# Projection phase as a software pipeline over three token blocks, squares summed on VectorE

## The chip, the cores and the metric

The kernel runs on the 8 cores of one Trainium2 chip. Each core computes two of the 16 batch rows, with no exchange between cores. The metric is the time of one execution in device microseconds on the slowest core. A core has TensorE (PE, matmuls; its weight loads are listed as PEld), VectorE (DVE), ScalarE (ACT), GpSimd (POOL) and SyncE (SP, which issues the DMAs here). Engines run their own instructions in order and wait for one another through semaphores.

## The reference

For x of 16 x 1024 x 256, with xn the layer norm of x:

```python
ct_q = xn @ Wd_q + bd_q                        # 256 -> 128
q = heads(ct_q @ Wu_q + bu_q) + heads(rope(ct_q @ Wq_r + bq_r))
ct_kv = xn @ Wd_kv + bd_kv
k = heads(ct_kv @ Wu_k + bu_k) + heads(rope(xn @ Wk_r + bk_r))
v = heads(ct_kv @ Wu_v + bu_v)
s = softmax(q k^T / sqrt(16 + 128 + 128)) v @ Wo + bo      # 16 heads of 16
h = gelu(rmsnorm(xn) @ ternary(w_up).T)        # 256 -> 1024
g = silu(rmsnorm(h) @ ternary(w_down).T)       # 1024 -> 256
out = x + s * g
```

`ternary(w)` is sign(w) where |w| exceeds half its mean absolute value, else 0.

## The kernel before, in words

`build_program` has two phases. `project` (line 288) makes q, k, v and the gate g for the core's 2048 tokens in N = 4 blocks of BT = 512 tokens; two blocks make a batch row. `attend` follows, with a barrier between them, and is untouched.

All tiles of `project` are laid out with channels on the 128 partitions and tokens along a row, after xn (f32) and y (xn scaled for the hidden layer, split into two f16 parts) have been transposed on TensorE. For a block n the work is:

- VectorE: statistics of the layer norm, `factors`, `normalise` (xn and y, line 759); GpSimd takes the roots (`roots`, line 930). ScalarE makes the upper f16 part of y, VectorE the lower (`lower_part`, line 776).
- TensorE: transposes of xn and y (lines 463, 476); ct for q and for k, v; products for q and k, those to be rotated by angles ("angles") and the others ("rest"), and v, all in f32 and all by `products` (line 490, matmul at 496).
- Hidden layer: eight up products (f16, four matmuls each). For each f of eight ScalarE does gelu, square into a ring of SQ_RING = 3 tiles, and the upper f16 part (lines 654 to 663); VectorE the lower part (`split`, line 788, the row is 791), GpSimd adds the squares in `sq_sum` (`add_squares`, line 936, the row is 943). Then the down products, 64 matmuls, all at the end of the block, the sum of squares over channels by matmul ("ss", line 589), the root of its mean (GpSimd, line 961), its reciprocal (VectorE, lines 859 to 870), and the gates, silu on ScalarE (line 682), with a table load before and after.
- q and k: VectorE multiplies with cos and sin (`products_with_angles`, line 800), GpSimd combines (`rotate`, line 945), VectorE adds the rest (line 836) and finds the largest size (`sizes`, line 883). ScalarE makes the high f16 halves (line 673), GpSimd the low ones (line 969). VectorE makes the diagonal keys `k_diag` (line 877). SyncE stores full values and both halves and, after block 1, loads the stacks of batch row 0 for attention.
- Sampled products: for batch row 0, eight pairs of matmuls with `k_diag` give sampled scores, whose maxima VectorE takes (`sampled_products`, line 171, and `sampled_maxima`, line 183). They run within block n = 2, all in the one PSUM bank `shared`, each waiting for the maxima of the one before.

The order of every engine's instructions is written out by hand in `body(b, n, hf, first)` for each engine; the seven PSUM banks are dealt in turn by the list `USES`, and `wait_for_bank` makes TensorE wait for the reader of a bank's previous user. Blocks overlap only in that the layer norm and transposes of n + 1 are done within block n. Ahead of the first block stand the loads, the rounding of both weight matrices to ternary f16 (VectorE, lines 915 and 756; GpSimd tests the second, line 984) and the layer norm of block 0.

## Time and profile before

| what | us |
| --- | --- |
| median of 3 runs | 454.09 (449.98, 454.09, 454.14) |
| the profiled execution | 451.81 |
| its span on core 1, the slowest core; all cores | 450.0; 443.9 to 450.0 |
| first exp of attention on core 1 | 181.26 |
| mean granted TensorE clock, core 1; cores 0 to 3, 4 to 7 (medians) | 0.947; 0.952, 0.966 |
| busy: TensorE, VectorE, ScalarE, GpSimd | 386.4, 204.5, 337.1, 115.3 |

The span runs from the first to the last instruction of a core. In the rows, "busy" is the time in which an engine has at least one instruction at work, so overlapping records aren't counted twice; a group's mean is the mean length of single records, and successive records of VectorE or ScalarE overlap by some hundredths of a microsecond. "idle before <-X" is idle time of the engine ahead of an instruction, and what ended it. A granted clock of 1.00 is 2.4 GHz and 0.50 is 1.2 GHz; a figure between them is a mean over a stretch.

### The profile page before, as it was taken

How to read it: one execution, taken by the hardware profiler on the slowest of the kernel's cores; microseconds unless marked ns; L12 is line 12 of the kernel's file. 1: busy time of each engine (PE TensorE's matmuls, PEld its weight loads, DVE VectorE, ACT ScalarE, POOL GpSimd, SP SyncE). 2: the span in 40 equal slices, each digit the busy share in tenths (PEclk: the TensorE clock that was granted, in tenths of full speed). 3: DMA queues.
4: the chain of work that ended last, by engine and by line, in shares of the span. 5: the costliest groups of instructions: out<-in, count | busy, mean ns of one | idle time of the engine just before them, and what ended most of it. 6: DMA issues, size and time to landing. Idle time of an engine off the chain costs nothing.

```text
span 450.0 us, 6287 instructions; the slowest of 8 cores (443.9 to 450.0 us)
## 1 busy us (share of the span) xinstructions
PE 386.4 (86%) x2366; PEld 140.4 (31%) x2366; DVE 204.5 (45%) x353; ACT 337.1 (75%) x421; POOL 115.3 (26%) x77
## 2 busy tenths in 40 slices
PE   7867899988678998999888888888899998888790
PEld 6423664563147446211111111111122221111260
DVE  5649979969775494221000007204512220076731
ACT  1664297737261973899999999999998889999700
POOL 4148654835354375000000000070000000006111
PEclk9688889899699989999999999999999999999996
DMA  6930143142653407200301403505200123032001
GB/s 206 231 98 1 47 119 70 56 109 63 138 110 84 109 1 187 47 1 0 51 0 29 92 0 69 144 5 115 71 2 23 48 54 64 1 85 71 29 27 54
DMA packets 24149, 30.50 MB, mean 68 GB/s; under 512 B 5072, under 2 KB 17168, under 8 KB 24112
## 3 DMA queue, kind: packets, MB, share of 16 engines
q1 hardware_dynamic: 24112, 30.04, 27.6%
q8 instruction: 20, 0.33, 0.3%
q14 instruction: 17, 0.14, 0.1%
HBM read 15.50 MB, written 10.55 MB: 58 GB/s over the span
## 4 chain that ended last, share of the span: by engine, by line
ACT 27%; PE 21%; issue 5%; DVE 5%; DVEq 0%
ACT probs L1391 27%; PE sums L1261 12%; PE scores L1295 4%; PE shared L1270 2%; DVE raw L1414 2%; DVE den_s L1436 2%; PE shared L179 1%; PE scores L1332 1%; PE scores L1331 0%; PE sums L1301 0%; DVE o L1439 0%; PE scores L1364 0%; PE sums L1270 0%; DVE den_max L1432 0%; PE scores L1349 0%
## 5 line engine op out<-in xcount | busy, mean ns | idle before, releaser
L1391 ACT ACTIVATE probs<-scores 128x1024 f32<-128x1024 f32 x256 | 236.5, 1150 | 11.8 <-PE scores L1295 11.4
L1261 PE MATMUL sums<-probs,v_ones 128*32 128x512 f32 x1024 | 136.4, 604 | 25.3 <-ACT probs L1391 19.3
L1295 PE MATMUL scores<-stack_q,stack_k 49*128 49x512 f16 x512 | 77.7, 381 | 2.1 <-PEq L240 2.1
L1414 DVE COPY raw<-sums 128x512 f32<-128x512 f32 x16 | 11.1, 692 | 125.5 <-PE sums L1261 125.5
L1567 POOL TENSOR_TENSOR gated_bias<-gate_s,bo_s 128x1024 f32<-128x1024 f32 x4 | 9.6, 2389 | 222.8 <-DMA x_r<-in_x 222.4
L1261 PEld LDWEIGHTS sums<-probs,v_ones 128*32 128x32 f32 x1024 | 20.6, 107 | 87.0 <-ACT probs L1391 81.9
L1295 PEld LDWEIGHTS scores<-stack_q,stack_k 49*128 49x128 f16 x512 | 14.7, 94 | 104.3 <-ACT probs L1391 93.4
L943 POOL TENSOR_TENSOR sq_sum<-sq_sum,sq 128x512 f32<-128x512 f32 x28 | 37.6, 1344 | 18.8 <-ACT sq L662 17.6
L496 PE MATMUL bank<-xT,pack 128*128 128x512 f32 x64 | 35.0, 691 | 5.7 <-DVE xT L786 2.9
L654 ACT ACTIVATE bank<-bank 128x512 f32<-128x512 f32 x32 | 19.1, 597 | 23.3 <-PE bank L496 23.2
L496 PE MATMUL bank<-wdn_t,h_parts 128*128 128x256 f16 x256 | 32.1, 289 | 1.8 <-DVE h_parts L791 1.8
L496 PE MATMUL bank<-yT,wup_t 128*128 128x512 f16 x128 | 33.1, 411 | 0.2
L496 PEld LDWEIGHTS bank<-wdn_t,h_parts 128*128 128x128 f16 x256 | 26.3, 104 | 7.5 <-DVE wdn_t L756 2.2
L1436 DVE RECIPROCAL den_s<-den_s 128x256 f32<-128x256 f32 (+1 forms) x16 | 28.0, 1752 | 0.6
L791 DVE TENSOR_TENSOR h_parts<-bank,h_parts 128x512 f16<-128x512 f32 x32 | 21.3, 684 | 14.7 <-ACT h_parts L663 14.5
L496 PE MATMUL bank<-ct,pack 128*128 128x512 f32 x48 | 25.3, 659 | 0.2 <-ACT ct L641 0.2
L682 ACT ACTIVATE gate_s<-bank,ms_r 128x256 f32<-128x256 f32 x16 | 6.2, 469 | 23.6 <-DVE ms_r L870 23.6
L186 DVE TENSOR_REDUCE maxima<-shared 128x16 f32<-128x512 f32 x16 | 11.0, 687 | 21.9 <-PE shared L179 21.9
L496 PEld LDWEIGHTS bank<-xT,pack 128*128 128x128 f32 x64 | 13.5, 221 | 22.2 <-issue 15.6
L496 PEld LDWEIGHTS bank<-yT,wup_t 128*128 128x128 f16 x128 | 13.1, 104 | 21.8 <-issue 9.9
L662 ACT ACTIVATE sq<-bank 128x512 f32<-128x512 f32 x28 | 16.7, 598 | 2.6 <-POOL sq_sum L943 1.8
L663 ACT CAST h_parts<-bank 128x512 f16<-128x512 f32 x32 | 18.5, 579 | 0.0
(125 smaller groups left out, 380.6 us busy)
## 6 DMA issues: line engine op xcount, KB each, us to landing
stack_q<-q_halves SPq DMA_DIRECT2D x48, 64.0 KB, 2.2
stack_k<-k_halves SPq DMA_DIRECT2D x48, 64.0 KB, 2.3
q_full<-rot_q SPq DMA_DIRECT2D x4, 512.0 KB, 4.4
k_full<-rot_k SPq DMA_DIRECT2D x4, 512.0 KB, 6.7
x_r<-in_x SPq DMA_DIRECT2D x4, 512.0 KB, 4.3
out<-x_r SPq DMA_DIRECT2D x8, 256.0 KB, 2.2
den_s<-raw SPq DMA_DIRECT2D x28, 64.0 KB, 2.3
o<-raw SPq DMA_DIRECT2D x28, 64.0 KB, 2.3
```

The source lines that it names most:

```text
L186: nc.vector.tensor_reduce(self.maxima[:, b, :, qt], region.rearrange("p (h s) -> p h s", h=H), AX.X, ALU.max).then_inc(self.max_free, 1)
L496: last = nc.tensor.matmul(bank[u % BANKS][:, at:at + width], w, m, start=(j == 0), stop=(j == len(pairs) - 1))
L654: nc.scalar.activation(hidden, hidden, ACT.Gelu).then_inc(gelu_done, 1)
L662: nc.scalar.activation(sq[:, f % SQ_RING], hidden, ACT.Square).then_inc(sq_ready, 1)
L663: nc.scalar.copy(h_parts[:, 0, f], hidden).then_inc(hhi_ready, 1)
L791: nc.vector.tensor_tensor(h_parts[:, 1, f], bank[use("up", f) % BANKS][:], h_parts[:, 0, f], ALU.subtract).then_inc(rd["up"], 1)
L943: nc.gpsimd.tensor_tensor(sq_sum[:], sq_sum[:], sq[:, f % SQ_RING], ALU.add).then_inc(sum_step, 1)
L1261: last = nc.tensor.matmul(sums[32 * j:32 * j + 32], v_ones[:, b, s % KT, g * GH + j], probs[:, s % 2, j], start=(s % KT == 0), stop=(s % K ...
L1295: mm = nc.tensor.matmul(scores[:, slot(G, s, i), r], sc.stack["k"][rows, g, col, s % KT * P:(s % KT + 1) * P], sc.stack["q"][rows, g, col, ...
L1391: nc.scalar.activation(probs[:, n % 2, 2 * i:2 * i + 2], scores[:, (2 * n + i) % RING], ACT.Exp, scale=SCORE_SCALE).then_inc(exp_done, 1)
L1414: nc.vector.tensor_copy(raw[:, G % 2, half * BT:(half + 1) * BT], sums[:]).then_inc(evacuated, 1)
L1436: nc.vector.reciprocal(den[rows, k, at], den[rows, k, at]).then_inc(rden_ready, 1)
```

## The change

Loads, `project`'s order on all five engines and its banks are rewritten; the arithmetic stays.

- Blocks are pipelined: the hidden layer of block m runs in eight slots (f = 0 to 7) together with ct, q, k, v of n = m + 1 and the layer norm and transposes of m + 2. Block 0's q, k, v are done ahead of the first slot. In the last slots (m = 3) stand the sampled products and maxima of batch row 0, in two banks in turn.
- The down products are cut by f: `down(m, f)` adds the part of f to two PSUM banks kept for it (5, 6), four slots late, so that the last four parts of m run in the slots of m + 1, and the gates of m there after slot 3. Up products turn over three banks (0 to 2), all others over two (3, 4).
- Squares are added by VectorE right behind each lower half, GpSimd has none. The diagonal keys move from VectorE to GpSimd. The second half of yT is read by VectorE, the first by ScalarE (both before). The test for negative entries of the second weight matrix moves from GpSimd to VectorE.
- The load of the first weight matrix moves behind those of the projections' weights, of half of cos and sin and of buv, and the other halves are loaded last; the first weights' raw values lie in `h_parts`. Stores have a semaphore for each part (full, high, low).

```diff
+    HIDDEN = [0, 1, 2]
+    PAIR = [3, 4]
+    DOWN = [5, 6]
...
     @block.tensor
+        def down(m, f):
+            if m == 0 and f == 0:
+                pe.wait_ge(rd["xT"], 4)
+                pe.wait_ge(ternary, 4)
+            if m and f == 0:
+                pe.wait_ge(rd["down"], NT * m)
+            pe.wait_ge(rd["up"], KF * m + f + 1)
+            for t in range(NT):
+                out = bank[DOWN[t // 2]][:, t % 2 * D:(t % 2 + 1) * D]
                 for i in range(2):
+                    last = nc.tensor.matmul(out, h_parts[:, i, f, t * P:(t + 1) * P], c["wdn"][:, f],
+                                            start=(f == 0 and i == 0 and t % 2 == 0), stop=(f == KF - 1 and i == 1),
+                                            skip_group_check=True)
+            last.then_inc(mm["down"], 1)
...
+        def slots_with_projections(m):
+            n = m + 1
+            up(m, 0)
+            if m == 0:
+                transpose_xn(1)
+            compress(n, 0)
+            if m:
+                down(m - 1, 4)
+            compress(n, 1)
+            up(m, 1)
+            q_angles(n, 0)
+            if m:
+                down(m - 1, 5)
+            q_angles(n, 1)
+            if m:
+                sum_of_squares(m - 1)
+            up(m, 2)
+            k_angles(n, 0)
+            if m:
+                down(m - 1, 6)
+            k_angles(n, 1)
+            up(m, 3)
+            transpose_y(n, 0)
+            if m:
+                down(m - 1, 7)
+            transpose_y(n, 1)
+            up(m, 4)
+            q_rest(n, 0)
+            q_rest(n, 1)
+            down(m, 0)
+            up(m, 5)
+            k_rest(n, 0)
+            down(m, 1)
+            k_rest(n, 1)
+            up(m, 6)
             if n + 1 < N:
+                transpose_xn(n + 1)
+            down(m, 2)
+            up(m, 7)
+            values(n, 0)
+            down(m, 3)
+            values(n, 1)
+        def last_slots(m):
+            for f in range(LAG):
+                up(m, f)
+                sampled(2 * f)
+                down(m - 1, f + LAG)
+                sampled(2 * f + 1)
+                if f == 1:
+                    sum_of_squares(m - 1)
+            for f in range(LAG, KF):
+                up(m, f)
+                for g in {4: (0, 1), 5: (2, 3), 6: (4,), 7: (5, 6)}[f]:
+                    down(m, g)
+            down(m, KF - 1)
+            sum_of_squares(m)
...
         pe.wait_ge(filled, 1)
...
+        transpose_xn(0)
+        pe.wait_ge(loaded["early_loaded"], 16)
+        compress(0, 0)
+        compress(0, 1)
+        pe.wait_ge(loaded["pack_loaded"], 16)
+        q_angles(0, 0)
+        q_angles(0, 1)
         total_sizes(0)
+        k_angles(0, 0)
+        k_angles(0, 1)
+        transpose_y(0, 0)
+        transpose_y(0, 1)
...
+        values(0, 0)
+        values(0, 1)
+        total_sizes(1)
...
     @block.scalar
+        def slots(m):
+            n = m + 1
+            projecting = n < N
+            hidden(m, 0)
+            if projecting:
+                read_ct(n, 0)
+                read_ct(n, 1)
+            hidden(m, 1)
+            if m == 0:
+                upper_part(1)
+            hidden(m, 2)
+            hidden(m, 3)
+            if projecting:
+                read_first_yT(n)
+            if m:
+                want_table(ACT.Silu, 2 * m)
+                gates(m - 1)
+                want_table(ACT.Gelu, 2 * m + 1)
+            hidden(m, 4)
+            hidden(m, 5)
+            if projecting:
+                upper_heads(n, 0)
+            hidden(m, 6)
+            if n + 1 < N:
+                upper_part(n + 1)
+            if projecting:
+                upper_heads(n, 1)
+            hidden(m, 7)
...
     @block.vector
+        def lower_hidden(m, f):
+
+            dve.wait_ge(hhi_ready, KF * m + f + 1)
+            nc.vector.tensor_tensor(h_parts[:, 1, f], region("up", m, f), h_parts[:, 0, f], ALU.subtract
                                     ).then_inc(rd["up"], 1)
...
+            if f:
+
+                dve.wait_ge(sq_ready, KF * m + f + 1)
+                if f > 1:
+                    dve.wait_ge(sum_step, (KF - 1) * m + f - 1)
+                total = sq_sum[:, m % 2]
+                nc.vector.tensor_tensor(total, total, sq[:, ((KF - 1) * m + f - 1) % SQ_RING], ALU.add
+                                        ).then_inc(sum_step, 1)
...
+        def slots_with_projections(m):
+            n = m + 1
+            normalising = n + 1 < N
+            if normalising:
+                statistics(n + 1)
+                variances(n + 1)
+            lower_hidden(m, 0)
+            with_angles(n, 0)
+            lower_hidden(m, 1)
+            with_angles(n, 1)
+            if m:
+                mean_square(m - 1)
+            if m == 0:
+                lower_part(1)
+            with_angles(n, 2)
+            lower_hidden(m, 2)
+            with_angles(n, 3)
+            read_second_yT(n)
+            if m:
+                gate_scale(m - 1)
+            if normalising:
+                factors(n + 1)
+            lower_hidden(m, 3)
+            if normalising:
+                normalise(n + 1)
+            with_rest(n, 4)
+            lower_hidden(m, 4)
+            with_rest(n, 5)
+            with_rest(n, 6)
+            lower_hidden(m, 5)
+            with_rest(n, 7)
+            if normalising:
+                scale_for_hidden(n + 1)
+            largest(n, 0)
+            if normalising:
+                read_xT(n + 1, 0)
+            lower_hidden(m, 6)
+            if normalising:
+                read_xT(n + 1, 1)
+            largest(n, 1)
+            read_values(n, 0)
+            lower_hidden(m, 7)
+            read_values(n, 1)
+            if normalising:
                 lower_part(n + 1)
...
     @block.gpsimd
+        def slots(m):
+            n = m + 1
+            projecting = n < N
+            if n + 1 < N:
+                roots(n + 1)
+            if m:
+                root_of_mean(m - 1)
+            if projecting:
+                rotate(n, 0)
+            if projecting:
+                rotate(n, 1)
+            if projecting:
+                lower_heads(n, 0)
+            if projecting:
+                lower_heads(n, 1)
+            if projecting:
+                diagonal_keys(n)
```

VectorE's order in the head: layer norm of 0, angles 0 and 1 of q, test of the first weights, angles of k, rounding, angles of k, second yT, statistics of 1, rest of q and k with `factors(1)`, `normalise(1)`, v, test of the second weights, xT of 1, rounding, y of 1, largest sizes, and then slot 0. On ScalarE the sum of sizes of the first weights follows both reads of ct, on TensorE its total follows q's angle products.

## Rows read from the trace of the kernel before

**Rows 1.** Windows by stage, core 1: window, its us, each engine's busy us, granted clock, DMA

```profile
0.00:28.70 28.70, 19.75 (x88) 13.30 (x88) 12.74 (x40) 11.75 (x14) 7.09 (x8) 0.88 0.76 209
28.70:67.40 38.70, 34.23 (x153) 20.05 (x154) 34.86 (x60) 22.99 (x40) 27.30 (x16) 0.84 0.18 49
67.40:103.00 35.60, 34.11 (x166) 19.24 (x164) 31.12 (x57) 23.09 (x40) 20.55 (x16) 0.92 0.32 74
103.00:150.20 47.20, 38.04 (x182) 20.40 (x181) 34.75 (x57) 23.51 (x41) 19.96 (x15) 0.89 0.51 110
150.20:181.30 31.10, 29.04 (x140) 16.64 (x138) 18.68 (x33) 19.34 (x35) 18.89 (x14) 0.91 0.32 83
181.30:450.00 268.70, 231.28 (x1644) 50.80 (x1642) 72.40 (x109) 236.41 (x256) 21.54 (x10) 0.99 0.19 45
```

**Rows 2.** Timeline of ScalarE in the third block: start us, us, [idle before <-releaser]

```profile
118.84 0.58 ACT L654 ACTIVATE bank<-bank 128x512 f32<-128x512 f32 x1 [9.35 <-PE bank L496]
```

**Rows 3.** Timeline, end of the projections and first exp

```profile
173.58 0.16 DVE L859 TENSOR_SCALAR ms_mean<-bank 128x4 f32<-128x4 f32 x1 [4.70 <-PE bank L589]
...
174.45 1.02 POOL L961 TENSOR_TENSOR ms_rms<-ms_mean,halfs 128x4 f32<-128x4 f32 x1
...
175.92 1.57 ACT L682 ACTIVATE gate_s<-bank,ms_r 128x256 f32<-128x256 f32 x4 [5.96 <-DVE ms_r L870]
177.50 1.28 ACT L628 ACT_TABLE_LOAD   x1
...
181.26 3.06 ACT L1391 ACTIVATE probs<-scores 128x1024 f32<-128x1024 f32 x3 [2.26 <-PE scores L1295]
```

**Rows 4.** VectorE's groups in the projections (busy us, mean ns); then two lines' own (ns min/median/max)

```profile
L791 DVE TENSOR_TENSOR h_parts<-bank,h_parts 128x512 f16<-128x512 f32 x32 | 21.3, 684 | 14.7 <-ACT h_parts L663 14.5
...
L719 DVE BATCH_NORM_STATS2 stats<-x_s 128x6 f32<-128x256 f32 x16 | 5.7, 413 | 2.5 <-DMA x_s<-in_x 2.4
...
L887 DVE TENSOR_REDUCE qk_max<-rot_q 128x1 f32<-128x1024 f32 x4 | 4.8, 1204 | 0.0
...
L756 DVE SCALAR_TENSOR_TENSOR wup_t<-raw_wup,limit,gate_s 128x2048 f16<-128x2048 f32 x1 | 2.3, 2343 | 0.0
...
L915 DVE TENSOR_SCALAR gate_s<-raw_wup,minus_limit 128x2048 f32<-128x2048 f32 x1 | 1.3, 1287 | 0.0
...
L779 DVE TENSOR_TENSOR y_parts<-y,y_parts x4: 1205/1220/1631, 14.5 to 135.5; 128x1024 f16<-128x1024 f32 x4
...
L877 DVE TENSOR_TENSOR k_diag<-high_k,blocks x4: 1002/1740/2458, 66.6 to 178.0; 128x512 f16<-128x512 f16 x4
```

**Rows 5.** Timeline of VectorE and GpSimd where they run side by side

```profile
54.38 1.37 DVE L766 TENSOR_SCALAR xn<-x_s,mean_var,ln_rstd 128x256 f32<-128x256 f32 x4
...
71.37 2.32 DVE L766 TENSOR_SCALAR xn<-x_s,mean_var,ln_rstd 128x256 f32<-128x256 f32 x4
...
82.30 2.68 POOL L943 TENSOR_TENSOR sq_sum<-sq_sum,sq 128x512 f32<-128x512 f32 x2
...
82.32 1.87 DVE L791 TENSOR_TENSOR h_parts<-bank,h_parts 128x512 f16<-128x512 f32 x3
...
94.60 2.13 POOL L969 TENSOR_TENSOR low_q<-rot_q,q_rows 128x1024 f16<-128x1024 f32 x1
...
94.66 2.10 DVE L865 TENSOR_SCALAR ms_rmse<-ms_rms 128x4 f32<-128x4 f32 x1 [1.13 <-POOL ms_rms L961]
```

**Rows 6.** Timeline of TensorE: first ct product; up and f32 products of the fourth block

```profile
13.56 3.75 PE L496 MATMUL bank<-xT,pack 128*128 128x512 f32 x4 [0.52 <-ACT xT L700]
...
149.10 3.63 PE L496 MATMUL bank<-yT,wup_t 128*128 128x512 f16 x16
...
154.28 3.68 PE L496 MATMUL bank<-xT,pack 128*128 128x512 f32 x8
```

**Rows 7.** DMA issues of the head: KB each, median us from issue to landing

```profile
raw_wup<-in_wup SPq DMA_DIRECT2D x1, 1024.0 KB, 7.8
```

**Rows 8.** ScalarE's group of gelus in the projections

```profile
L654 ACT ACTIVATE bank<-bank 128x512 f32<-128x512 f32 x32 | 19.1, 597 | 23.3 <-PE bank L496 23.2
```

More of the change, by code:

```diff
@@ L333, in project @@
     unused = sb("unused", [1, 2 * N + 1])
+    blocks = sb("blocks", [P, H])
     def high(name, b, tokens):
@@ new lines, in project, with region @@
+    turn = 0
+    for m in range(N):
+        for f in range(KF):
+            order.append((("up", m, f), HIDDEN[(KF * m + f) % len(HIDDEN)]))
+            for u in pair_uses(m, f):
+                order.append((u, PAIR[turn % 2]))
+                turn += 1
+    order.append((("ss", N - 1, 0), PAIR[turn % 2]))
+    bank_of, user_before = {}, {}
+    latest = {}
+    for u, i in order:
+        bank_of[u], user_before[u] = i, latest.get(i)
+        latest[i] = u
+    def region(*u):
+        return bank[bank_of[u]][:]
@@ L461, in _, with claim @@
+        stores(1)
+        for part in ("high", "low"):
+            sp.wait_ge(stored[part], 32 * HB)
+        sc.load_unit_rows(sp)
+        for g in range(NG):
+            sc.load_group(sp, 0, g)
+        stores(2)
+        stores(3)
+        sc.store_shifts(sp, sp.wait_ge, 0)
+        for g in range(NG):
+            sc.load_shifts(sp, sp.wait_ge, 0, g)
+        for part in ("full", "high", "low"):
+            sp.wait_ge(stored[part], 32 * N)
     @block.tensor
     def _(pe):
-        def transpose_xn(m, n, first):
-            u = use("xT")
+        def claim(kind, n, i):
+            if user_before[kind, n, i]:
+                pe.wait_ge(*read_value(*user_before[kind, n, i]))
+            return region(kind, n, i)
@@ L490, in products @@
-        def products(n, first, kind, i, pairs, width=BT, at=0, done=True, wait=True, signal=None):
-            u = use(kind, 1 - i if kind == "down" else i)
-            if wait:
-                wait_for_bank(pe, u, n, first)
-            for j, (w, m) in enumerate(pairs):
-                last = nc.tensor.matmul(bank[u % BANKS][:, at:at + width], w, m, start=(j == 0),
-                                        stop=(j == len(pairs) - 1))
-            if done:
-                last.then_inc(mm[signal or kind], 1)
@@ L501, in compress, with transpose_y, products @@
-        def compress(n, first, i):
+        def transpose_y(n, k):
+            pe.wait_ge(ylo_ready, n + 1)
+            out = claim(f"yT{k}", n, 0).bitcast(F16).rearrange("p (a t) -> p a t", a=2)
+            for i in range(2):
+                for t in range(NT):
+                    last = nc.tensor.transpose(out[:, i, t * P:(t + 1) * P], y_parts[:, i, t, k * P:(k + 1) * P],
+                                               c["eye16"][:])
+            last.then_inc(mm["yT"], 1)
+        def products(out, pairs, signal):
+            for j, (w, m) in enumerate(pairs):
+                last = nc.tensor.matmul(out, w, m, start=(j == 0), stop=(j == len(pairs) - 1))
+            if signal is not None:
+                last.then_inc(signal, 1)
@@ new lines, in last_slots @@
+        def last_slots(m):
[12 more added lines that the diff above has]
+            sum_of_squares(m)
+            for i in range(WARM_PRODUCTS):
+                nc.tensor.matmul(shared[:], c["wup"][:, 0, 0:P], c["wup"][:, 1, 0:BT], start=True, stop=True)
@@ L705, in _, with statistics @@
         read_ct(0, 0)
-        read_yT(0)
+        read_ct(0, 1)
+        sum_sizes(0, "wup")
+        read_first_yT(0)
+        upper_heads(0, 0)
         sum_sizes(1, "wdn")
-        each_block(act, body)
+        upper_heads(0, 1)
+        act.wait_ge(ternary, 2)
+        for m in range(N):
+            slots(m)
+        want_table(ACT.Silu, 1)
+        gates(N - 1)
+        want_table(ACT.Exp, 2 * N)
     @block.vector
     def _(dve):
-        def statistics(m, buf, loads):
-            if loads:
-                dve.wait_ge(x_loaded[buf], 16 * loads)
+        def statistics(n):
+            if n:
+                dve.wait_ge(x_loaded[n % 2], 16 * ((n + 1) // 2))
+                dve.wait_ge(y_ready, n)
```

738 lines of the change are left out of this document (331 added, 407 removed).

## The prediction, made before the change was run

> **What bounds the kernel now.** I read the windows by stage first [rows 1], cut where a block's lower halves end and the next begin. The span of 450.0 us has two parts: projections up to 181.3, attention behind it. In attention ScalarE is busy 236.4 of 268.7 us; the change touches nothing there. In the projections there are a head of 28.7 us and four blocks of 38.7, 35.6, 47.2 and 31.1 us. In the steady second block VectorE is busy 31.12 of 35.6 us and TensorE 34.11 at a mean granted clock of 0.92: two engines are nearly full, ScalarE (23.1) and GpSimd (20.6) are not. A reader should see that overlapping blocks can win little there, as overlap removes idle time and VectorE has 4.5 us of it.
>
> The third block is 11.6 us longer than the second with much the same work. Its rows show why: the sampled products share one bank, each waits for VectorE's maxima of the last, and the up products are queued behind them, so ScalarE sits 9.35 us before its next gelu [rows 2].
>
> The end of the projections is a chain: mean of squares at 173.58, root, factor, gates at 175.92, a table load, barrier, and the first exp at 181.26 [rows 3]: 7.7 us.
>
> **What VectorE does in a steady block afterwards.** I start from its busy 31.1 us in the second block [rows 1] and price each edit.
> - Diagonal keys go to GpSimd: they took 2.4 us beside GpSimd's work and 1.0 alone (1740 is a mean of the two) [rows 4]. Minus 2.4.
> - Three stalls inside busy records go, as GpSimd no longer adds squares there: the xn scaling took 2.32 against 1.37 us, the y scaling the same, and ms_rmse, four elements a partition, 2.10 (it ended when GpSimd's low_q of 94.60 ended) [rows 5]. Minus 3.7 (0.9, 0.9, and 1.9 if 0.2 is its own). What is left is 25.0.
> - Seven additions of squares, 128x512 f32, both inputs in SBUF. VectorE does no such thing before. The nearest row is the lower part of y, 1024 elements with two SBUF inputs in 1.22 us [rows 4], so 0.6 each and 4.2 us. Below: 0.5 each (k_diag in f16 alone, 1.0 for 512, speaks against less); above: GpSimd's end of 1.3 each would be 9.1.
> - The second yT copy, 1024 f16 from PSUM: a 512 copy or sum takes 0.60 (0.68 less the 0.08 by which records overlap) [rows 4], so 1.1; it lies between 0.6 (if f16 goes by pairs) and 1.2 (the lower part of y).
> The work is 30.3 us. TensorE's own, at full clock, is hardly less: an up product of 16 matmuls runs 3.63 us, an f32 product of 8 passes 3.68 [rows 6], thus 0.22 us and 0.43 us a matmul; 32 up (6.9), 64 down at half that (7.0), ct 3.4, angles and rest of q and k 8.6, v, sums and transposes 4.4: 30.3 us.
>
> **Where VectorE stands still.** The order is written out, and I follow one block with a time on each instruction.
> - Squares against GpSimd. Addition 5 comes right after the second half of q is ready; ScalarE's high half (1.0) ends then, and GpSimd starts low_q (2.13 us) 0.2 us before the addition. Addition 6 meets low_k in the same way. Trace: an instruction of two SBUF inputs, or a scaling SBUF to SBUF, that starts just behind a GpSimd instruction lasts until that one ends (2.10 beside low_q; y_parts 1.63 against 1.22; k_diag 2.46), while the lower halves, which read PSUM and one SBUF tile, keep their 0.6 beside a GpSimd addition (three in 1.87) [rows 4, 5]. So 1.9 and 2.0 us a block. If it never happens, 0; if low, diagonal keys and rotations all meet one, 6.
> - The first k product needs the bank that q's second product left, since the product of sums takes a turn between; VectorE reads that bank and asks for k at once: 4 passes of 0.43 plus the signal, 1.9.
> - The second yT half stands on TensorE behind a down part and needs the bank of k's last angles: 1.5.
> - Gelu 4 stands behind the gates (1.6) and a table load with its first use (1.5) on ScalarE [rows 3] after VectorE's scale for them, while VectorE has xn and one sum to do: 0.7.
> That is 8.0 us, and the block takes 38.3, against 35.6 before. A slower clock adds to the second and third item only.
>
> [...]
>
> **The five parts.**
> - Head: 51.4 us until VectorE reaches the first slot. Block 0 now has its q, k, v before any hidden part, and VectorE reads nearly all of it; the first ct product started at 13.56 behind ScalarE's sum of 1.9 us, which is now later, so near 11.7; of its passes and those of the second some run at the halved clock (1.2 GHz; four in 3.75 us [rows 6]), and both end near 16; q's angle products are read by 21. The total of wup's sizes is queued ahead of k's products, and ScalarE sums (1.9) only behind both ct reads (18.2); the load itself, which landed after 7.8 us at a front place [rows 7], is moved behind pack2, half the angles and buv, near 17 to 18. So limits at 21, test 1.3, k's angles, rounding 2.3 [rows 4], end 29.3 with the last of k's angles. Then VectorE has in one row: yT 1.1, statistics 2.0 (four of 0.35 and their small ones), q and k rest 2.6, factors 0.9, xn 1.3, v 1.4, test of wdn 1.3, xT 1.2, rounding 2.3, y 1.3, largest 2.2 = 17.6, and about 4.5 of standing behind low_q, low_k and the diagonal keys. 29.3 + 17.6 + 4.5 = 51.4. Bounds: 47 (no standing) to 55 (all at halved clock). TensorE and ScalarE run ahead by three hidden parts and then wait for its lower half, so hiding nothing more.
> - Slots with m = 0: no sums, no gates, so 1.9 and 0.7 fall away, but rotation of k meets factors: 36.9.
> - m = 1: 38.3.
> - m = 2: no third layer norm, y, xT: 7.9 us less work, 22.4. Waits 1.9, 1.5, 2.0 and 1.4, and gelu 4 is now late by 2.9: 32.1. TensorE needs 28.5.
> - Last: ScalarE reaches gate and table work at 9 us, gelu 4 at 13.6, four hidden parts at 1.6 each (gelu, square, cast of 0.6 less their overlap [rows 8]) to 20, lower half, down and sums to 22.4, then 7.0 of the end chain (7.7 less the 0.7 that the root waited for low_k until 174.45) [rows 3]: 29.4, and 29.3 with what the first slot has ahead. The sampled maxima fit beside it: the 11.6 us of the third block are gone, and the stores of block 2, behind SyncE's stack loads of batch 0 now, are asked for only a block later.
> Sum: 51.4 + 36.9 + 38.3 + 32.1 + 29.3 = 188.0 against 181.3. So +6.7 us. The profiled run is 451.81 (span 450.0 and 1.8 around it), which would be 458.5; the median shown is 454.09, 0.5% above, and I put the forecast at 460.
>
> **Rivals.**
> - VectorE keeps its work and loses the waits. Place: additions 5 and 6, and the head. If ScalarE's high halves come so that low_q and low_k run beside lower halves and PSUM reads, and TensorE is a product ahead, slots take 31, 31 and 28.5 (TensorE's own), the head 49, the end 27: 166.5, or 15 us less: 439. For it: the third block's 11.6 us do go, and 49 us of the 181.3 have VectorE idle. Against: additions and halves follow the same event. The change breaks even when the 8.0 of waits in a steady block and their like fall by 2.2 us in each of the three. Chance of over 1% faster: 0.30.
> - About half of the waits come: 454. Chance 0.22.
> - TensorE becomes the bound. It is denser; in blocks before it was granted 0.84 to 0.92. At 0.81 its 30.3 become 37.4, and with products and reads in alternation 41, 41 and 38 a block: 13 us beyond the forecast, 472. For it: the third bank turn makes it wait for readers. Against: attention is as dense at 0.99. This is the upper part of slower.
> - The change does not do what it says, since VectorE only starts with the first hidden block at 51 instead of 36: this is in the head above, not apart.
>
> **Numbers.** The likeliest is the forecast (0.48 with the TensorE case, slower by over 1%, which is about what a measurement of this kernel can tell from none), 460; its own range 455 to 468. Same 0.22, faster 0.30. The range reaches from 441, near the first rival, to 471, near the third.
>
> **What would show it.** VectorE's first lower half near 51 us; blocks of 37, 38 and 32 us; additions of 0.6 to 0.7 us with two in seven near 2; TensorE idle 7 us a block in waits for VectorE's reads; first exp near 188. Wrong if the first exp comes before 181, if no addition is over 1 us, or if VectorE shows idle time over 6 us in a steady slot block.

## The result, and the profile after

The changed kernel takes 462.36 us (median of ten executions, 459.39 to 483.07) against 453.04 (449.98 to 454.14) before: a ratio of 1.0207, interval 1.0174 to 1.024. It is slower by about 2%. The forecast was 460; as a difference it was some 6 us over the 454.09 shown, and 9.3 were measured. Single executions in which one half of the chip ran at a lower clock are left out of the ratios, but not of the medians.

The profiled execution took 459.73 us; its slowest core, 5, has a span of 456.6. The windows of the changed kernel, cut where VectorE begins a slot block (those of before are [rows 1]): the head, the slots of m = 0, 1, 2, the last slots, attention. Columns are the window, its us, busy us of TensorE, its weight loads, VectorE, ScalarE and GpSimd, then granted clock and DMA.

```profile
0.00:49.30 49.30, 36.29 (x122) 21.86 (x123) 36.28 (x79) 14.34 (x19) 19.59 (x15) 0.83 0.56 169
49.30:84.40 35.10, 28.05 (x128) 14.88 (x127) 33.95 (x62) 19.06 (x31) 13.92 (x8) 0.95 0.26 73
84.40:123.20 38.80, 32.49 (x166) 17.91 (x166) 33.03 (x64) 22.69 (x38) 14.14 (x9) 1.00 0.56 134
123.20:156.40 33.20, 29.28 (x155) 16.54 (x153) 23.22 (x38) 20.96 (x36) 12.22 (x8) 1.00 0.25 63
156.40:186.20 29.80, 23.27 (x158) 15.03 (x158) 16.48 (x35) 20.35 (x38) 2.02 (x2) 0.97 0.02 4
186.20:456.60 270.40, 233.84 (x1644) 51.35 (x1642) 72.43 (x108) 236.46 (x256) 21.54 (x10) 0.98 0.19 45
```

What to see: the projections end at 186.2 instead of 181.3. Add VectorE's column over the five windows of each kernel. Before [rows 1] it is 132.2 busy and 49.1 idle; after it is 143.0 busy and 43.2 idle. The change took 5.9 us of VectorE's idle time away and put 10.8 us of busy time in; the 10.8 are a balance of the work given, the work taken, and the time in which its instructions stood beside GpSimd. Both profiles are of one core each; the median over all eight cores of the first exp is 179.8 before and 185.9 after (+6.1), and of what lies behind it 268.3 and 269.4 (+1.1). These two medians, 185.9 and 269.4, are what every experiment below is compared with (experiments on the kernel before: with 179.8 and 268.3). They add up to 7.2 us; the remaining 2.1 of the 9.3 lie in how far each kernel's other executions are from its profiled one, and no trace shows them. TensorE was granted 1.00 in the second and third slot block, where the second and third block before had 0.92 and 0.89.

The group of the additions, VectorE, changed kernel up to 186 us: count, busy us, mean ns, idle before.

```profile
L906 DVE TENSOR_TENSOR sq_sum<-sq_sum,sq 128x512 f32<-128x512 f32 x28 | 24.0, 857 | 0.0
```

The median of these records is 682 ns, but their mean 857: 28 times 0.175 is 4.9 us in which additions stood behind something. Four records make it up: 1.08 us at 58.79, 2.53 at 76.61, 2.53 at 115.38 and 1.50 at 154.39. The timeline of VectorE and GpSimd shows behind what:

```profile
70.57 0.68 DVE L906 TENSOR_TENSOR sq_sum<-sq_sum,sq 128x512 f32<-128x512 f32 x1
70.69 2.56 POOL L1106 TENSOR_TENSOR low_q<-rot_q,q_rows 128x1024 f16<-128x1024 f32 x1 [6.93 <-ACT q_rows L718]
71.83 2.54 DVE L875 TENSOR_SCALAR y<-x_s,mean_var,ln_c 128x256 f32<-128x256 f32 x4
...
76.47 2.12 POOL L1106 TENSOR_TENSOR low_k<-rot_k,high_k 128x1024 f16<-128x1024 f32 x1 [3.22 <-ACT high_k L718]
76.61 2.53 DVE L906 TENSOR_TENSOR sq_sum<-sq_sum,sq 128x512 f32<-128x512 f32 x1
...
94.18 0.75 DVE L920 SCALAR_TENSOR_TENSOR rot_k<-bank,pack,cos_s 128x512 f32<-128x512 f32 x1 [2.11 <-PE bank L499]
...
99.31 0.69 DVE L892 COPY yT<-bank 128x1024 f16<-128x1024 f16 x1 [1.20 <-PE bank L493]
...
106.21 0.69 DVE L898 TENSOR_TENSOR h_parts<-bank,h_parts 128x512 f16<-128x512 f32 x1 [1.27 <-ACT h_parts L749]
...
126.85 0.75 DVE L920 SCALAR_TENSOR_TENSOR rot_q<-bank,pack,cos_s 128x512 f32<-128x512 f32 x1 [2.96 <-PE bank L499]
...
144.98 0.69 DVE L898 TENSOR_TENSOR h_parts<-bank,h_parts 128x512 f16<-128x512 f32 x1 [3.46 <-ACT h_parts L749]
```

Addition 6 starts 0.14 us behind low_k and lasts 2.53 us. Addition 5 (70.57) comes first and keeps its 0.68; then it is GpSimd's low_q that lasts 2.56, where it took 2.13 before [rows 5], and the four scalings of y behind it stand, 2.54 us against 1.37. The other rows are VectorE's waits: the first of k's angles, the second half of yT, gelu 4's part behind the gates, and one more, the first of q's angles.

The end of the phase: the gates, the first products of attention and its first exps, changed kernel.

```profile
182.02 1.57 ACT L727 ACTIVATE gate_s<-bank,ms_r 128x256 f32<-128x256 f32 x4 [2.84 <-DVE ms_r L965]
...
185.54 1.04 PE L1460 MATMUL scores<-stack_q,stack_k 49*128 49x512 f16 x4 [3.51 <-PEq L229]
186.19 1.94 ACT L1556 ACTIVATE probs<-scores 128x1024 f32<-128x1024 f32 x2 [1.09 <-PE scores L1460]
186.51 2.07 PE L1466 MATMUL sums<-gate_s,v_ones 128*128 128x512 f32 x2
...
190.02 1.02 ACT L1556 ACTIVATE probs<-scores 128x1024 f32<-128x1024 f32 x1 [1.89 <-PE scores L1460]
```

and the same two products before:

```profile
180.83 0.61 PE L1295 MATMUL scores<-stack_q,stack_k 49*128 49x512 f16 x4 [2.06 <-PEq L240]
...
181.37 1.12 PE L1301 MATMUL sums<-gate_s,v_ones 128*128 128x512 f32 x2
```

Now TensorE comes to attention after 3.51 us of nothing, not 2.06, and its products take nearly twice as long (1.04 against 0.61, 2.07 against 1.12): the halved clock, 1.2 GHz (granted clock 0.50 from 185.5 to 190 us, where the kernel before has 1.00 at the same products). ScalarE then waits 1.89 us between its first exps. Attention itself was not touched; experiment 8 tests whether this is its +1.1 us.

### The profile page after: what moved, and what is told of

It reads as the page before. It is cut to its first block, busy times and chain, and to the rows that moved or that the text cites. A ratio compares the mean times of both kernels' runs of the same rounds, so it can differ in the third digit from the quotient of the medians.

```text
span 456.6 us, 6332 instructions; the slowest of 8 cores (452.9 to 456.6 us)
## 1 busy us (share of the span) xinstructions
PE 383.2 (84%) x2366; PEld 137.6 (30%) x2366; DVE 215.4 (47%) x382; ACT 333.9 (73%) x416; POOL 83.4 (18%) x52
## 4 chain that ended last, share of the span: by engine, by line
ACT 27%; PE 21%; issue 5%; DVE 5%; DVEq 0%
ACT probs L1556 27%; PE sums L1426 12%; PE scores L1460 4%; PE shared L1435 2%; DVE raw L1579 2%; DVE den_s L1601 2%; PE sums L1466 1%; PE shared L168 1%; PE scores L1497 1%; PE scores L1496 0%; DVE o L1604 0%; PE scores L1529 0%; PE sums L1435 0%; DVE den_max L1597 0%; PE scores L1514 0%
## 5 line engine op out<-in xcount | busy, mean ns | idle before, releaser
L1426 PE MATMUL sums<-probs,v_ones 128*32 128x512 f32 x1024 | 136.4, 604 | 25.3 <-ACT probs L1556 19.3
L499 PE MATMUL bank<-xT,pack 128*128 128x512 f32 x64 | 34.0, 667 | 6.0 <-DVE xT L887 2.5
L499 PE MATMUL bank<-yT,wup_t 128*128 128x512 f16 x128 | 34.6, 394 | 0.0
L563 PEld LDWEIGHTS bank<-wdn_t,h_parts 128*128 128x128 f16 x256 | 24.6, 98 | 17.6 <-ACT gate_s L727 6.2
L906 DVE TENSOR_TENSOR sq_sum<-sq_sum,sq 128x512 f32<-128x512 f32 x28 | 24.0, 857 | 0.0
L499 PEld LDWEIGHTS bank<-xT,pack 128*128 128x128 f32 x64 | 12.5, 212 | 21.1 <-issue 13.4
L175 DVE TENSOR_REDUCE maxima<-shared 128x16 f32<-128x512 f32 x8 | 5.5, 693 | 24.6 <-PE shared L168 24.6
L1649 DVE TENSOR_TENSOR gated<-shared,gate_s 128x256 f32<-128x256 f32 x10 | 4.2, 424 | 27.0 <-PE shared L1435 27.0
```

The lines of the kernel that those rows point to most:

```text
L499: last = nc.tensor.matmul(out, w, m, start=(j == 0), stop=(j == len(pairs) - 1))
L563: last = nc.tensor.matmul(out, h_parts[:, i, f, t * P:(t + 1) * P], c["wdn"][:, f], start=(f == 0 and i == 0 and t % 2 == 0), stop=(f == K ...
L906: nc.vector.tensor_tensor(total, total, sq[:, ((KF - 1) * m + f - 1) % SQ_RING], ALU.add).then_inc(sum_step, 1)
L1426: last = nc.tensor.matmul(sums[32 * j:32 * j + 32], v_ones[:, b, s % KT, g * GH + j], probs[:, s % 2, j], start=(s % KT == 0), stop=(s % K ...
```

## The experiments

The theory: VectorE sets the length of a slot block, through the squares, through what stands beside GpSimd, and through waits for TensorE's two alternating banks. The rivals: TensorE sets it, or the pipeline's order costs time by itself whoever adds the squares. "First exp" and "rest" are the medians described above, each from one profiled execution. Experiments 9 and 12 are one kernel profiled twice, with first exps of 177.8 and 179.4 and rests of 267.4 and 267.6, so a difference of 1 to 2 us in the first exp alone shows little. Each ratio is to the kernel before on the same chip, where its median was 455.77 (experiments 1 to 4), 456.73 (5 to 8), 461.15 (9 to 11) and 460.17 (12); ratios are not compared between chips.

**1. The squares back on GpSimd.** `squares_on_gpsimd`:

```diff
@@ vector, lower_hidden(m, f)
-                nc.vector.tensor_tensor(total, total, sq[:, ((KF - 1) * m + f - 1) % SQ_RING], ALU.add
-                                        ).then_inc(sum_step, 1)
@@ gpsimd, slots(m)
+            add_squares(1)
             if m:
                 root_of_mean(m - 1)
...
+            add_squares(2)
             if projecting:
                 rotate(n, 1)
+            add_squares(3, 4, 5)
             if projecting:
                 lower_heads(n, 0)
+            add_squares(6)
             if projecting:
                 lower_heads(n, 1)
+            add_squares(7)
```

> The changed kernel with its 28 additions of squares back on GpSimd, the rest kept. If VectorE's own row of work sets the slots: each block with projections loses 4.2 us of additions and the one that stands behind low_k (1.9), and gets back some standing of its scalings behind GpSimd's additions (up to 1.3 each, two a block): 2 to 4 us a block shorter, first exp near 178 instead of 186.2, about 454. If GpSimd becomes the late one (its busy time in a block goes from 14 to 23 us of 38, and the rotations and low halves stand behind additions): no gain or slower, 462 or more, with VectorE idle before the rest of q and k.

Measured: 456.9 us, ratio 1.0119 (1.0078 to 1.016); first exp 182.4, rest 269.8. The first branch had expected 178 and 454; about half of its gain came. The squares on VectorE cost 3.5 us of the 6.1, less than their own time of 16.8 (28 at a pitch of 0.60), because waits take much of the place. VectorE's waits of this kernel up to 190 us (total, times, longest):

```profile
DVE h_parts L898 <- ACT h_parts L749: 15.6, 7, 4.3
DVE rot_q L912 <- PE bank L499: 10.2, 3, 5.1
```

and of the changed kernel:

```profile
DVE h_parts L898 <- ACT h_parts L749: 10.5, 7, 3.6
DVE rot_q L920 <- PE bank L499: 8.4, 3, 4.5
```

With 16.8 us less to do, VectorE waits 6.9 us more in these two rows alone. It still ends 2.6 us after the kernel before, so the squares are not the whole loss.

**2. The sums of squares out of the alternating banks.** `sums_in_shared_bank`:

```diff
...
-                [("qk", n, 0), ("qk", n, 1)] + [("ss", m - 1, 0)] * (m > 0),
+                [("qk", n, 0), ("qk", n, 1)],
...
 def region(*u):
+        if u[0] == "ss" and u[1] < N - 1:
+            return shared[:]
...
```

> The changed kernel with the products of the sums of squares of blocks 0 to 2 in the bank `shared` instead of taking a turn of the two banks. If k's first product waits for that turn, VectorE's idle time of 2.11 before k's first angles goes in the slots of m = 1 and 2: 3.5 to 4.2 us less, about 458.5. If TensorE would have been late there anyway (its down part and up product stand before it): under 1 us.

Measured: 460.08, ratio 1.0182 (1.0131 to 1.0232); first exp 184.9, 1.0 less and not the 3.5 to 4.2 expected; a difference so small is not shown by one profile. The wait for k's angles, second slot block, in this kernel:

```profile
95.00 0.75 DVE L926 SCALAR_TENSOR_TENSOR rot_k<-bank,pack,cos_s 128x512 f32<-128x512 f32 x1 [1.12 <-PE bank L505]
```

It is 1.12 us where it was 2.11, and the same in the third slot block. That much the record shows: the bank was only part of the wait. TensorE has an up product (1.02 us) and the k product (1.88) to do there anyway, and reaches VectorE's need 1.1 us late without any bank wait. This expectation took the whole wait for the bank's.

**3. The largest sizes of q ahead of the scaling of y.** `largest_before_scaling`: a reduction of 1.21 us then lies beside low_q, and the scalings come when GpSimd is done:

```diff
             with_rest(n, 7)
+            largest(n, 0)
             if normalising:
                 scale_for_hidden(n + 1)
-            largest(n, 0)
```

> The changed kernel with the search for the largest size of q ahead of the scaling of y instead of behind it, for m = 0 and 1; same instructions. If the scaling (2.54 us against 1.37) and the sixth addition of squares (2.53 against 0.68) are long because GpSimd's low_q and low_k run just then: the scaling falls to 1.4 to 1.6, the addition to 0.68, perhaps the seventh meets the diagonal keys (1.3): 1.5 to 3 us a block, 3 to 6 in all, about 458. If they are long for what they read, as f32 from SBUF, and not for GpSimd: no change in either record, and none in the time.

Measured: 457.32, ratio 1.01 (1.0029 to 1.017); first exp 181.2, which is 4.7 less and in the range. Its timeline in the first slot block, core 7:

```profile
74.04 1.42 DVE L875 TENSOR_SCALAR y<-x_s,mean_var,ln_c 128x256 f32<-128x256 f32 x4
...
76.58 0.68 DVE L906 TENSOR_TENSOR sq_sum<-sq_sum,sq 128x512 f32<-128x512 f32 x1
...
77.57 2.13 POOL L1106 TENSOR_TENSOR low_k<-rot_k,high_k 128x1024 f16<-128x1024 f32 x1 [3.23 <-ACT high_k L718]
...
80.17 1.35 DVE L906 TENSOR_TENSOR sq_sum<-sq_sum,sq 128x512 f32<-128x512 f32 x1
```

The scalings are back to 1.42 us from 2.54. Addition 6 now ends before low_k starts, and keeps 0.68; addition 7 meets the diagonal keys instead (they follow low_k at once) and takes 1.35. Same work, another order of two lines, and the mean of the 28 additions falls from 857 to 772 ns, 2.4 us in all; the scalings of two blocks give back 2.2. Together that is the 4.7 measured. Standing time beside GpSimd is thus the largest single part of the loss that was taken back.

**4. One more instruction for VectorE behind each lower half's wait.** `extra_vector_op`, 0.60 us 32 times:

```diff
 def lower_hidden(m, f):
             dve.wait_ge(hhi_ready, KF * m + f + 1)
+            nc.vector.tensor_tensor(extra[:], region("up", m, f), h_parts[:, 0, f], ALU.subtract
...
```

> The changed kernel with each lower half computed once more into a spare tile (32 more VectorE instructions of 0.6 us, reading PSUM and SBUF; 24 of them in slots with projections, 14.4 us). If VectorE sets the slots: 12 to 15 us longer for these and little for the last eight, about 475. If TensorE or the exchange of banks sets them: under 5 us.

Measured: 474.15, ratio 1.0475 (1.0444 to 1.0505); first exp 198.7, +12.8 of 19.2 us added, as expected. In this profile cores 4 and 5 were granted 0.81 for most of the projections (first exps 205.5 and 201.3); the six others have a median of 196.8, +10.9. So a good half to two thirds of what VectorE is given arrive at the end.

**5. Each up product computed twice.** `extra_tensor_ops`:

```diff
 def up(m, f):
...
-            products(claim("up", m, f), [(c["wup"][:, k, f * P:(f + 1) * P], yT[:, m % 2, k, i]) for k in range(KD)
-                                         for i in range(2)], mm["up"])
+            out = claim("up", m, f)
+            for signal in (None, mm["up"]):
+                products(out, [(c["wup"][:, k, f * P:(f + 1) * P], yT[:, m % 2, k, i]) for k in range(KD)
+                               for i in range(2)], signal)
```

> The changed kernel with each up product computed twice (32 times four f16 matmuls of 0.22 us, 0.86 us each, 27.5 us of TensorE work, 20.6 of them in the slots with projections). If VectorE sets the slots, TensorE's idle time takes part of it: m = 0 has 7 us idle, m = 1 6.3, m = 2 3.9; about a third to a half shows, 8 to 12 us, near 472. If TensorE sets them all of it shows: 25 us and more, 488.

Measured: 478.08, the median of 471.86, 473.24, 482.91 and 484.93, of which only the first two could enter a ratio, so none is given; first exp 197.7 in the execution of 471.86, +11.8 of 27.5 added, within the 8 to 12 of the first branch. 0.43 of TensorE's extra work arrives, against 0.57 to 0.67 of VectorE's. Neither is free: both engines lie close behind one another, and VectorE is the tighter of the two. That it alone is the bound isn't shown, as the extra instruction of experiment 4 also delays the release of TensorE's bank.

**6. The kernel before with the squares on VectorE.** `before_squares_on_vector`, the other half of the pair to experiment 1:

```diff
@@ vector, split(n, f)
+            if f:
...
+                nc.vector.tensor_tensor(sq_sum[:], sq_sum[:], sq[:, f % SQ_RING], ALU.add).then_inc(sum_step, 1)
@@ gpsimd
-            add_squares(range(1, KF // 2))
             rotate(0, "q")
-            add_squares(range(KF // 2, KF - 2))
             rotate(1, "k")
-            add_squares(range(KF - 2, KF))
```

> The kernel before with one part of the change alone: VectorE adds the squares behind each lower half, GpSimd none. If VectorE's work sets the blocks before too (31.1 of 35.6 us busy): plus 4.2 us a block, minus 2 to 3.7 of standing beside GpSimd's additions, and ScalarE no longer waits for the sums (1.8 once a block): between -1 and +2.5 us a block, 450 to 462, most likely 456. If TensorE's order sets them: no change, 453, within 1 us.

Measured: 461.23, ratio 1.0119 (0.999 to 1.0248); first exp 188.9, +9.1. That is near the upper end of what was expected (-4 to +10 over four blocks) and far above the likeliest, 456. The expectation had ScalarE's waits for the sums, 1.8 a block, go away. The traces show otherwise: ScalarE's square waited for GpSimd's additions once in the kernel before, 1.8 us (core 1), and for VectorE's three times here, 6.3 us (core 7). The additions here are of 676 to 1384 ns, none over 2; two of seven in a block run beside GpSimd's rotations (1.38 and 1.15 us at 85.48 and 87.39). With experiment 1 this makes a table of four (first exp, us):

| | squares on GpSimd | squares on VectorE | the move costs |
| --- | --- | --- | --- |
| order before | 179.8 | 188.9 | 9.1 |
| pipeline of three blocks | 182.4 | 185.9 | 3.5 |
| the pipeline costs | +2.6 | -3.0 | |

By this table the change is a worse order for the squares on GpSimd and a better one for squares on VectorE. The two numbers in its last line are not much over the 1.6 us by which one kernel's two profiles differ. The 179.8 also comes from a profile in which TensorE was granted 0.81 for longer on cores 0 to 3 (first exps 180.0 to 181.3) than on cores 4 to 7 (176.5 to 179.6), which the three others don't have; without it both 9.1 and 2.6 would be about 1 us larger, by the median of cores 4 to 7, and -3.0 the same. Its gain, 3.0 us, is smaller than what the squares take from the kernel before.

**7. The kernel before without the sampled products.** `before_no_sampled`:

```diff
             def sampled(qt):
-                if n == HB:
-                    sc.sampled_products(nc, pe, shared[:], 0, qt)
+                pass
...
```

> The kernel before with the eight sampled products and maxima of batch row 0 left out (their maxima are set to zero, so the output differs). It prices what the change had to win by moving them to the last slots. If the third block is long because of their one bank: 10 to 12 us less, near 442, with the third block at 36 us. If the third block is long for SyncE's stack loads and the stores behind them: under 5 us.

Measured: 444.43, ratio 0.9768 (0.9644 to 0.9892); first exp 171.6, 8.2 less; 10 to 12 had been expected. Its third block:

```profile
101.00:140.00 39.00, 35.55 (x181) 19.98 (x180) 31.56 (x51) 26.62 (x46) 20.87 (x15) 1.00 0.40 94
```

47.2 us [rows 1] became 39.0, still 3.4 above the second block. So 8.2 us is what the sampled products in the third block cost; part of it may be the clock, 0.89 there before and 1.00 here. The rest of its 11.6 has another cause, which no run shows. The changed kernel puts them in the last slots, and its last window of 29.8 us is no longer than the 31.1 before. No run took them out of the changed kernel, so that they cost nothing there is read from this, not shown.

**8. More spare products ahead of attention.** `warm_20`:

```diff
-    WARM_PRODUCTS = 8
+    WARM_PRODUCTS = 20
```

> The changed kernel with 20 instead of 8 spare products of TensorE behind the last sums. The first exp comes at 186.2, but the next ones stand 1.9 and 1.1 us behind TensorE, whose products then run at half the rate (two in 2.07 us against 1.12 before). If that is the clock, lowered after 3.5 us of idle TensorE: the first products run at the full rate and 1.5 to 2.5 us go, about 460.5. If it is the order of attention's first products: nothing.

Measured: 460.91, ratio 1.0123 (1.0026 to 1.0219); first exp 185.7, rest 267.6, which is 1.8 less. Its first attention products:

```profile
184.21 4.48 PE L645 MATMUL shared<-wup_t 128*128 128x512 f16 x20
...
189.62 0.61 PE L1460 MATMUL scores<-stack_q,stack_k 49*128 49x512 f16 x4 [0.93 <-PEq L229]
190.15 1.13 PE L1466 MATMUL sums<-gate_s,v_ones 128*128 128x512 f32 x2
```

After 20 products TensorE was idle for 0.93 us, not 3.51, and the same instructions are back to 0.61 and 1.13, at a granted clock of 1.00. That settles the part behind the first exp.

**9 and 10. Edits together.** `three_edits_together` joins the edits of 2, 3 and 8; `gpsimd_squares_two_edits` those of 1, 2 and 8. Both ran on one chip.

> The changed kernel with the three edits that were tried alone: largest size before the scaling of y (first exp 4.7 us earlier), sums of squares in `shared` (1.0), 20 spare products (1.8 behind the first exp). If they act on different waits they add up: first exp near 180.2 and 267.6 behind it, 7.5 us less than the changed kernel, within 1% of the kernel before. If the waits hide one another: 3 to 5 us less, still over 1% slower than before.

> The changed kernel with the squares added by GpSimd, the sums in `shared` and 20 spare products. Squares on GpSimd alone brought the first exp to 182.4. If VectorE is no longer what sets the slots there (it waited 15.6 us for ScalarE and 19 for TensorE's products), the freed bank turn now counts more than 1.0: first exp at 179 to 181, and 2 us less behind it, a ratio to before of 0.995 to 1.005. If the pipeline of three blocks were itself worth something it would be below 0.99.

Measured: 451.77, ratio 0.9823 (0.9743 to 0.9902), first exp 177.8, rest 267.4; and 453.16, ratio 0.9851 (0.9784 to 0.9917), first exp 181.8, rest 267.2. For the three edits 180.2 and 267.6 had been expected if they add up, and they do. In the other kernel the freed bank turn was expected to count for more than 1.0 us; the first exp is 0.6 earlier than in experiment 1 and later than the 179 to 181 forecast. The squares on VectorE, with the swapped lines, end 4.0 us earlier than those on GpSimd without them, or 2.4 by the repeat (experiment 12); GpSimd's squares with the swap were not tried. On this chip the kernel before had a median of 461.15 us, though, and no execution under 456, so its ratios say little about another chip, and the first was repeated on another.

**11. The kernel before with the sampled products in its last block.** `before_sampled_last`, the same chip:

```diff
-                if n == HB:
+                if n == N - 1:
                     sc.sampled_products(nc, pe, shared[:], 0, qt)
```

and likewise for the maxima, the shifts' store and load.

> The kernel before with one part of the change alone: the sampled products and maxima of batch row 0 move from the third block to the fourth, where VectorE is busy 18.7 of 31.1 us, and the loads of the shifts behind the last stores. Left out altogether they gave 8.2 us (first exp at 171.6). If VectorE's free time in the last block takes them: 4 to 7 us of it, first exp at 173 to 176, ratio 0.985 to 0.991. If the exchange through the one bank costs the same anywhere: no change, first exp near 180, or later where the shifts' DMAs (8 us behind the last maximum) end after the gates.

Measured: 459.55, ratio 0.9999 (0.9955 to 1.0042), first exp 178.4, rest 274.3. It answers the question only in part, as the windows of its slowest core, 4, show:

```profile
66.00:101.00 35.00, 34.35 (x160) 20.58 (x158) 29.12 (x55) 21.33 (x37) 18.54 (x15) 0.82 0.30 76
101.00:148.00 47.00, 46.35 (x192) 25.48 (x191) 33.96 (x52) 31.88 (x55) 25.06 (x19) 0.81 0.54 119
148.00:182.00 34.00, 29.94 (x133) 16.15 (x131) 21.92 (x37) 13.36 (x23) 16.21 (x12) 0.81 0.28 64
```

On cores 4 and 5 TensorE was granted 0.81 from 66 us on, and in the middle window of core 4 it is busy 46.35 of 47.00 us: a slower clock bounds these two cores, not the order (first exps 184.7 and 184.6). The six others were granted nearly the full clock from 40 to 137 us and 0.81 from there to about 290, which also lengthened attention (rest 274.3). Their first exps are 175.2 to 178.5, median 178.2, against 180.0 to 181.3 on cores 0 to 3 of the kernel before, which had a similar 36 to 53 us at 0.81. So some 2 us come forward by the move alone, less than the 4 to 7 expected; what the clock hid of it is open.

**12. The three edits again, on another chip.** `three_edits_again` is the kernel of experiment 9.

> The same kernel as three_edits_together. There the ratio to the kernel before was 0.982, but the profile of before_sampled_last, from the same chip, shows a granted clock of 0.81 from 66 us on, which the traces of the first runs of before show for 9 to 57 us only. By the traces without it, the first exp at 177.8 against 179.8 and 267.4 against 268.3 behind it, it should be 0.993 to 0.995. If the 0.982 was the kernel's own: 0.982 again on any chip. If it came from the clock that the kernel before was granted there: 0.990 to 0.997 where before takes 450 to 456 us.

Measured: 452.35 (twelve executions), ratio 0.9977 (0.9936 to 1.0017); first exp 179.4, rest 267.6. The kernel with the three edits takes the same time on both chips (451.77 and 452.35). The fastest execution of the kernel before was 456.12 on the first and 450.55 on this one. The repeat is the fairer one: the three edits take 10 us from the changed kernel and bring it level with the one before, not past it.

## Why the prediction came out

**The sum.** Forecast against measured in us: head 51.4 and 49.3; slots 36.9, 38.3, 32.1 and 35.1, 38.8, 33.2; last 29.3 and 29.8; first exp 188.0 and 186.2 in the profiled core. The terms were off by 2.1, 1.8, 0.5, 1.1 and 0.5. That the sum is off by only 1.8 is in part luck: head and first slots were forecast too long, the other three parts too short. The first lower half, forecast near 51, ran at 51.31. The steady block's balance was near too: 34.2 busy with the standing and 4.1 of waits forecast, 33.0 and 5.8 measured. The prediction would have called itself wrong at over 6 us of idle time there, so this sign held by little.

**What the additions cost.** 0.6 each at a pitch, as forecast, so the bound of 0.5 to 1.3 is settled at its lower part. Addition 6 beside low_k was forecast at 1.9 to 2.0 more and stood 1.85.

**The step that failed in it** is addition 5. The text had GpSimd start low_q 0.2 us ahead of it. In the trace VectorE starts 0.12 us earlier (70.57 and 70.69), so nothing happened to the addition; low_q became longer by 0.4 and the scaling of y stood 1.17 instead. In m = 1 it is the same, and in m = 2 additions 5 and 6 both kept 0.68. So of two long additions in seven, forecast for all three blocks, one came in m = 0 and m = 1 and none near 2 us in m = 2 (its seventh took 1.50). The sum hardly moved, but the place did, and experiment 3 could be made only from the trace. The Trainium skill, SBUF — State Buffer, "Who interferes with whom", says that the order of issue decides which of the two engines blocks; the rows agree with it, the addition at 0.68 and low_q at 2.56 in one order, the addition at 2.53 and low_k at 2.12 in the other. In m = 1 low_q's record starts 0.01 us ahead of the addition's and it is still GpSimd that stands, so within some hundredths of a microsecond the records don't tell who was first.

**Waits.** The first k product was forecast at 1.9 and shows 2.11, yT 1.5 and 1.20, gelu 4 0.7 and 1.27 in m = 1, 2.9 and 3.46 in m = 2. The mechanism for k was only half right: experiment 2 took away the bank and left 1.1 of it. A wait for q's first angles (0.96 in m = 1 and 2.96 in m = 2) was missed; in m = 2 it stands in the place of the standing that did not come. With yT below its term, the waits of m = 1 came to 5.8 instead of 4.1. The second yT copy took a pitch of 0.60 and not 1.1: the term was 0.5 too large in each block.

**Head.** 51.4 was 2.1 too long. It contained 4.5 of standing beside GpSimd, and no run took it apart, but the trace of the changed kernel does. The last of k's angles ends at 30.0, 0.7 later than forecast; the test of the first weights before it took 2.26 us, not 1.3. Behind it VectorE needed 19.3 us and not 22.1: the yT copy was 0.5 shorter, and it stood for only 2.1 us, of which 1.75 were one step of four elements a partition that lasted 1.91 us beside low_q, and 0.3 the test of the second weights. That is the other term that was mis-sized.

**Behind the first exp** the forecast had nothing. +1.1 us came from TensorE's idle time at the barrier and the halved clock; experiment 8 takes it back.

**The rivals.** That VectorE would lose its waits (439) failed: they were replaced. TensorE as the bound through its clock (472) failed: in m = 1 and m = 2 the clock was 1.00, and experiment 5 shows less than half of added TensorE work at the end. (Its counter-argument, that attention is as dense at 0.99, was misread: TensorE is busy 231.28 of 268.70 us there, 0.86, and 0.96 in the second block [rows 1].) "About half of the waits come" (454) is what experiment 3's order comes nearest to.

**Where the gain of the sampled products went.** They cost 8.2 us in the third block (experiment 7), and the last slots seem to hide them. Against it stand the 3.5 us of the squares and what the pipeline costs besides: with squares on GpSimd it ends at 182.4, which is 10.8 later than the kernel before without sampled products. How much of that is the head, in which block 0's projections have no hidden part beside them, and how much is waits for banks, no run separated; experiment 11 was meant to bound it, and the clock spoiled most of it. The windows only show by subtraction that neither part got shorter: the three slot blocks take 107.1 us and the three blocks before without sampled products 105.4, head and last slots 79.1 against 75.9 for the head and the third block before. The cause of this part stays open.

## What to carry to other kernels

Before overlapping stages, add up each engine's busy and idle time over them: here the overlap could recover idle time of VectorE, and the change recovered 5.9 us and spent 10.8 on the same engine. When work moves to VectorE with both inputs in SBUF, price it by what GpSimd runs at that moment, and look in the trace for an instruction that keeps its length there. Here the reduction did (1.21 us beside low_q), and the scaling, which also reads a single tile but from SBUF to SBUF, did not (2.54 for 1.37). Swapping these two neighbours was worth 4.7 us, more than the 3.5 for moving all 28 additions away. Look at the idle time ahead of the next phase's first matmuls as well.

## What the runs showed of the hardware that was not expected

- Who comes first decides who stands, and the change-over is narrow. An addition that starts 0.39 us ahead of a 2.13 us GpSimd instruction, or up to 0.03 us behind it by the records, keeps 0.68 us and makes that one 2.29 to 2.70 long. At 0.14 to 0.15 us behind it the addition took 2.53 and GpSimd kept 2.13. Of 288 such pairs, in the slot blocks of all cores of the changed kernel and of experiments 2, 3, 5, 8, 9 (the three edits) and 12, each falls on one side or the other; none lies between 0.03 and 0.14.
- Behind 3.51 us of idle time TensorE's first products of attention ran at the halved clock (granted 0.50), and behind 2.06 us (kernel before) and 0.93 us (experiment 8) at the full one. The price was 1.8 us in this kernel.
- Stretches at a granted clock of 0.81 stand in the traces of the kernel before (some 10 to 55 us a core), of experiment 11 (some 150 us a core) and of experiment 4 (some 140 us, on cores 4 and 5 alone). In the projections of the other profiles there are at most 3 us of it on a core, with nearly the same arithmetic. Two cores can have it while the other two of their die don't: cores 4 and 5 of experiment 11 were granted 0.81 from 66 us on, cores 6 and 7 from 137 us. The median of the kernel before differed between chips (453.04 to 461.15), that of the three edits did not (452.35 and 451.77). Why is open.
- A copy of 1024 f16 elements from PSUM by VectorE has a pitch of 0.60 us, that of 512 f32 elements.
